# VectorE adds the value bias while it empties the projection's PSUM tiles, in place of a ScalarE copy and a GpSimd addition

**Profile.** How to read it: one execution, slowest core, us unless ns; L and a number is a source line. 1 busy time by engine, 2 the same in 40 slices (tenths; PEclk the granted TensorE clock), 3 DMA queues, 4 the chain that set the end, 5 groups by cost and what they waited for, 6 DMA issues and landing times. The chain is left out here.

```text
span 6218.8 us, 78650 instructions
## 1 busy us (share of the span) xinstructions
PE 5311.1 (85%) x25344; PEld 2720.8 (44%) x25344; DVE 3889.8 (63%) x5682; ACT 2398.8 (39%) x2772; POOL 2599.2 (42%) x1277
## 2 busy tenths in 40 slices
PE   6888888888888887999999999677769989999996
PEld 3354444444453533444443444366634444344442
DVE  5756555656556433766767767356666767777774
ACT  2424333333434251444434444444414333433343
POOL 1424242333424251555655556300014555555556
PEclk7989889999899897999999999788869989999998
DMA  4222131322222112232332332223232232313230
GB/s 124 65 62 79 50 86 41 83 64 64 69 55 82 49 35 61 71 92 70 91 90 57 87 86 70 78 85 105 78 95 69 64 83 67 93 49 89 62 86 28
DMA packets 337280, 453.15 MB, mean 73 GB/s; under 512 B 65282, under 2 KB 229506, under 8 KB 336898
## 3 DMA queue, kind: packets, MB, share of 16 engines
q1 hardware_dynamic: 336898, 448.04, 25.8%
HBM read 225.59 MB, written 68.68 MB: 47 GB/s over the span
## 5 line engine op out<-in xcount | busy, mean ns | idle before, releaser
L1300 POOL TENSOR_TENSOR L_probs<-L_probs,L_edge_t 128x1024 f32<-128x1024 f32 x768 | 1854.8, 2417 | 2307.1 <-ACT L_probs L884 2282.0
L1051 DVE TENSOR_REDUCE L_max_part<-L_small 128x1 f32<-128x512 f32 x2880 | 1865.6, 684 | 1202.1 <-PE L_small L612 1174.2
L612 PE MATMUL L_small<-L_k_stack,L_q_stack 96*128 96x512 f32 (+1 forms) x2880 | 1279.0, 499 | 261.6 <-DVE L_max_part L1051 217.4
L884 ACT ACTIVATE L_probs<-L_big 128x1024 f32<-128x1024 f32 x768 | 786.9, 1025 | 1781.2 <-PE L_big L643 1779.9
L1096 DVE TENSOR_TENSOR L_probs<-L_big,L_edge_t 128x1024 f32<-128x1024 f32 x768 | 936.6, 1220 | 356.4 <-ACT L_big L884 349.9
L643 PE MATMUL L_big<-L_q_stack,L_k_stack 98*128 98x512 f32 (+1 forms) x3072 | 1003.1, 442 | 142.1 <-DVE L_probs L1096 49.2
L612 PEld LDWEIGHTS L_small<-L_k_stack,L_q_stack 96*128 96x128 f32 (+1 forms) x2880 | 547.2, 200 | 1084.9 <-DVE L_max_part L1051 742.8
L657 PE MATMUL L_pv<-L_probs,L_v 128*32 128x512 f32 x6144 | 897.4, 659 | 0.3
L663 PE MATMUL L_rowsum<-L_probs,ones 128*32 128x512 f32 x6144 | 848.6, 626 | 0.0
L643 PEld LDWEIGHTS L_big<-L_q_stack,L_k_stack 98*128 98x128 f32 (+1 forms) x3072 | 601.1, 207 | 438.7 <-DVE L_probs L1096 129.6
L884 ACT ACTIVATE L_big<-L_big 128x1024 f32<-128x1024 f32 x768 | 783.2, 1020 | 23.8 <-PE L_big L643 23.4
(11 more groups left out here) (118 smaller groups left out, 4671.8 us busy)
## 6 DMA issues: line engine op xcount, KB each, us to landing
L_edge_t<-adj_turned SPq DMA_DIRECT2D x256, 256.0 KB, 5.1
L_q_stack<-L_split_hi SPq DMA_DIRECT2D x384, 128.0 KB, 2.4
L_k_stack<-L_split_hi SPq DMA_DIRECT2D x384, 128.0 KB, 2.4
L_adj<-in_adj SPq DMA_DIRECT2D x128, 256.0 KB, 3.1
adj_turned<-L_edge_t SPq DMA_DIRECT2D x128, 256.0 KB, 2.1
L_adj<-in_adj SPq DMA_DIRECT2D x64, 512.0 KB, 3.7
L_q_stack<-L_split_lo SPq DMA_DIRECT2D x192, 128.0 KB, 2.4
L_k_stack<-L_split_lo SPq DMA_DIRECT2D x192, 128.0 KB, 2.4
```

Source lines behind the costliest of these rows:

```text
L612: pe.matmul(tile[:, :], qs[g][0:k_max, h, c * P:(c + 1) * P], ks[g][0:k_max, h, mh * HALF:(mh + 1) * HALF], start=True, stop=True).then_in ...
L884: act.activation(out, tile[:, :], ACT.Exp).then_inc(exp_done, 1)
L1051: dve.tensor_reduce(max_part[:, h * NC + c, mh:mh + 1], tile[:, :], AX.X, ALU.max).then_inc(max_taken, 1)
L1300: pool.tensor_tensor(pr, pr, et[:, mc, None, nh * HALF:(nh + 1) * HALF].to_broadcast([P, 2, HALF]), ALU.mult).then_inc(probs_ready[0], 1)
```

**Starting point.**

| what | before |
| --- | --- |
| time, median of 3 runs | 6222.51 us (6216.61 to 6225.18) |
| profiled execution: its time, its span | 6220.56 us, 6218.8 us |
| PE busy | 5311.1 us, 85% of the span |
| DVE busy | 3889.8 us, 63% |
| ACT busy | 2398.8 us, 39% |
| POOL busy | 2599.2 us, 42% |
| POOL's bias addition (L1292) | 48 of 2362 ns, 113.4 us; idle before it, 293.1 us, all of it for ACT's copy (L872) |
| POOL's edge product (L1300) | 768 of 2417 ns; idle before it 2307.1 us, 2282.0 us of it for ACT's exponentials |
| PE's product with v (L657) | 6144 matmuls, idle before them 0.3 us |

**Reference program.**

```python
# L0, L1, L3 (L0 normalises x first; L0 and L3 project again and normalise behind it)
q = (x @ Wq + bq).reshape(B, N, H, Hd).transpose(0, 2, 1, 3)
k = (x @ Wk + bk).reshape(B, N, H, Hd).transpose(0, 2, 1, 3)
v = (x @ Wv + bv).reshape(B, N, H, Hd).transpose(0, 2, 1, 3)   # bv: what the change is about
logits = einsum('bhnd,bhmd->bhnm', q, k) / sqrt(Hd)             # + a term from the adjacency
attn = softmax(logits, axis=-1)                                 # L0: weighted by the adjacency
out = einsum('bhnm,bhmd->bhnd', attn, v)
```

**Modification.** DVE takes each value tile out of PSUM and adds the bias in one `tensor_tensor`; its semaphore `v_ready` now also releases the PSUM tile. ACT's `copy_v` and POOL's `bias_v` are removed. ACT's place between them is kept for `copy_pv`, which copies the last products of the graph. In the first graph DVE takes the tiles behind its two `split` operations. The counters of the tile ring skip two on ACT. The core of the diff:

```diff
             def project_v(b, j):
                 pe.wait_ge(xt_ready, (b + 1) * 4)
-                tile = big_slot(v_copied, b * 2 + j + 1)
+                tile = big_slot(v_ready, b * 2 + j + 1)
...
-            def copy_v(b, j):
-                act.wait_ge(v_made, b * 2 + j + 1)
-                wait_from(act, pv_done, step_no(b, 0, 0))
-                act.activation(v_sb[:, j * HC:(j + 1) * HC, :].rearrange("p c d -> p (c d)"), big_slot()[:, :], ACT.Copy
-                               ).then_inc(v_copied, 1)
...
                 if g == 1 and not last:
-                    copy_v(b + 1, 0)
+                    skip_big(2)
                 copy_pv(b, 2 * g + 1)
-                if g == 1 and not last:
-                    copy_v(b + 1, 1)
...
+            def take_v(b, j):
+                dve.wait_ge(v_made, b * 2 + j + 1)
+                wait_from(dve, pv_done, step_no(b, 0, 0))
+                dve.tensor_tensor(v_sb[:, j * HC:(j + 1) * HC, :], big_slot()[:, :].rearrange("p (c d) -> p c d", d=D),
+                                  bv_bc[:, None, :].to_broadcast([P, HC, D]), ALU.add).then_inc(v_ready, 1)
...
                 if g == 1 and not last:
-                    skip_big(2)
+                    take_v(b + 1, 0)
+                    take_v(b + 1, 1)
                     if is_l0:
                         edge_factor(b + 1, 0, NC - 1)
...
-            def bias_v(b, j):
-                pool.wait_ge(v_copied, b * 2 + j + 1)
-                part = v_sb[:, j * HC:(j + 1) * HC, :]
-                pool.tensor_tensor(part, part, rows(bv_bc), ALU.add).then_inc(v_ready, 1)
...
-                if not last:
-                    bias_v(b + 1, 0)
-                    bias_v(b + 1, 1)
```

More of the change, by code:

```diff
@@ L169, in attention_layer @@
         bias_loaded = [sem(f"bias_loaded{g}") for g in range(G)]
-        v_made, v_copied, v_ready = sem("v_made"), sem("v_copied"), sem("v_ready")
+        v_made, v_ready = sem("v_made"), sem("v_ready")
         max_scored, max_taken = sem("max_scored"), sem("max_taken")
@@ L807, in ring_readers @@
                     small_hist[:] = [(max_taken, unit_no(b, 0, MAX_UNITS - 1) + 1), (max_rows_ready, b * G + 1)]
-                    big_hist[:] = [(v_copied, b * 2 + 1), (v_copied, b * 2 + 2)]
+                    big_hist[:] = [(v_ready, b * 2 + 1), (v_ready, b * 2 + 2)]
             graph(0, True, False)
@@ L839, in skip_small, with skip_big @@
                 n_small += count
+            def skip_big(count):
+                nonlocal n_big
+                n_big += count
             def copy_adj_t(b, nh, job):
@@ L951, in _ @@
             copy_qk(0, 0, 1)
-            copy_v(0, 0)
-            copy_v(0, 1)
+            skip_big(2)
             copy_qk(0, 1, 0)
@@ L1238, in _ @@
             split(0, 0, 1)
+            take_v(0, 0)
+            take_v(0, 1)
             for what, i in prologue_jobs(is_l0):
@@ L1376, in _ @@
                     rstd(xln_mv, xln_var, xln_rstd, hf)
-            bias_v(0, 0)
-            bias_v(0, 1)
             if is_l1:
```

**Estimate beforehand.** The prediction took PE's chain at a graph's end as the limit, with ACT's copies and POOL's additions nearly all off it. It charged 2.8 us for later scores, counted no gain, and forecast 6224 us, range 6211 to 6240.

**After the run.** New time over old: 1.0059, so slower.

The changed kernel takes 6256.83 us in the median (6254.41 to 6261.41); the kernel before, timed beside it, 6220.49 us (6216.61 to 6225.18). The ratio is 1.0059, 95% interval 1.0044 to 1.0074: slower by some 36 us. The profiled execution has a span of 6259.6 us and a mean granted clock of 0.887, before 6218.8 us and 0.894.

A forecast was written before the change was run, and what follows sets the result against it.

The forecast's parts named there:

- DVE has room: At graph boundaries, VectorE stood idle 15.13 us (L3) and 10.77 us (L0) until PE had finished, so it could take the tiles.
- The later release: In L1 and L3, the next graph's second score waits for the second value tile: 14 starts 0.2 us later, 2.8 us lost.
- GpSimd's additions: At the end of a graph, the 113.4 us of bias additions on POOL were claimed to be nearly all off the path.
- The strongest way to the other side: Lower clock behind 14 boundaries, up to 3.4 us each, some 6255 us; slower by over 0.2% had chance 0.12.

**Why the prediction was wrong.**

**The main cause.** The kernel is 36 us slower mainly because the jump back of VectorE's loop now lies behind its second take of a value tile. The jump takes 3.3 us at the boundary that was followed (5238.0 to 5241.3 us), and VectorE could have gone on with the next graph 2.2 us behind the branch. A wait for the second value projection, added alone to the kernel before so that its jump comes equally late, made that kernel 0.70 per cent slower (6262.79 against 6219.91 us); moving the jump ahead of the two takes, with the operations of every engine in the same order, cut the change's loss from 0.59 to 0.17 per cent (6229.12 us). The two layers differ. In L1 the loss is all the jump's: a graph behind a jump back took 189.0 us before, 194.3 us with the change and 187.7 us with the jump moved. In L3 (201.4 us before, 204.8 us with the change) the late jump alone was enough for the loss (204.8 us), but moving it did not take the loss away (204.8 us): there the change has a second way to the same loss.

**"DVE has room" is the step that failed.** The prediction read VectorE's idle time at the boundary (15.13 us in L3, until PE had finished) as room for two operations of 1.22 us. The sum of the operations did fit. But that boundary is the one ahead of the loop's first pass, with no jump in it. At the others VectorE was idle as well (13.7 us, from 5199.5 us at one of them), but there its loop's jump has to fit in ahead of the first maximum, and before the change it was over in time: the branch was at 5197.1 us, while VectorE still worked off operations, and the next register operation at 5200.4 us. No busy share counts that jump, and the prediction has no term for it. Taking the tile of the last projection pins the jump behind it. The first maximum of a graph then began 7.2 to 9.3 us behind the start of the second projection half, in place of 5.84 us, and TensorE waited for it (1.80 us at the boundary that was followed, before 0.56 us).

**The later release: its size was right, its price by itself nothing.** The prediction charged 14 x 0.2 = 2.8 us for VectorE's 1.22 us against ScalarE's 1.02 us. The second score does start 0.2 us later (first maximum at 6.04 in place of 5.84 us where no jump stands between). With the jump ahead, VectorE copying and GpSimd adding, that lateness stayed and the kernel took 0.9989 of the time before (0.9979 to 0.9998).

**What was left out: GpSimd's relief.** GpSimd's additions were indeed off the path: the kernel before without them took 1.0008 of its time (0.9996 to 1.0020). But without them GpSimd starts its edge products earlier, and together with the takes on VectorE that costs L3 its second loss: with the jump moved, L3's graphs took 204.8 us, and 201.4 us once GpSimd added again. (L1's went the other way, from 187.7 to 190.5 us.) How it costs this is not shown. A collision was seen: the second of the earlier products began just ahead of VectorE's first edge operation, which then took 2.55 in place of 0.48 us. But the kernel before has one such operation of 2.54 us in each of these graphs, a little later, and takes 201.4 us; without the additions but with ScalarE's copies the collision was there and four of five graphs took 201.4 us; and in the changed kernel the last two of these graphs have no such collision at their start and took 204.8 us.

**The clock.** The strongest way to the other side was named as a lower clock behind the boundary, caused by the later score, at 6255 us, and 6256.83 us came out. In part it happened. The stretches of 13 us behind two boundaries in the changed kernel (columns: busy by engine, granted clock, DMA share, GB/s):

```profile
4832.10:4845.10 13.00, 11.86 (x36) 5.93 (x36) 10.41 (x16) 5.24 (x6) 7.06 (x3) 0.61 0.90 247
5034.40:5047.40 13.00, 8.74 (x24) 4.74 (x28) 10.52 (x13) 5.36 (x6) 5.46 (x3) 0.69 0.87 241
```

Before, the same stretches had 0.61 and 0.87. The first boundary has no jump back and is as it was; at the second PE was busy for 8.74 of the 13 us, before for 11.23, and the clock is lower. But the trigger that was named is not enough: with the jump moved, VectorE copying and GpSimd adding, the second score was as late as in the changed kernel and the stretches of 13 us at the same place had 0.61 to 0.74 at all five jumps of L3, before 0.87, and yet L3's graphs took 201.4 us and nothing was lost. That the time came out so near 6255 us is luck.

The clock has a part in the loss all the same. The five graphs of L1 that follow a jump back, in the kernel before, in the changed one, and with the jump moved:

```profile
2850.54:3795.64 945.10, 867.76 (x4375) 390.63 (x4371) 664.33 (x920) 391.97 (x420) 536.50 (x280) 0.94 0.29 80
2846.44:3818.16 971.72, 881.80 (x4374) 396.74 (x4371) 676.58 (x930) 383.12 (x410) 514.02 (x271) 0.91 0.29 78
2848.63:3787.14 938.51, 862.29 (x4374) 389.07 (x4370) 676.86 (x930) 382.86 (x410) 513.51 (x270) 0.95 0.29 81
```

Of the 26.6 us by which they grew, 14.0 us are PE's busy time for the same matmuls, with the granted clock down from 0.94 to 0.91: TensorE spent more of the time at the lower of its two levels, 1.2 GHz. With the jump moved both come back. So in L1, by PE's busy time, about half of what the late jump cost was PE running slower, and the rest PE standing still; in L1 and L3 together PE's busy time grew by 12.3 us of 40.3 us.

**Open.** A graph of L3 in its loop took 201.4 or 204.8 us in nearly every kernel, with little between, so small delays cost nothing or 3.4 us; and a graph of L1 grew by 5.3 us though its first maximum came only 1.4 to 2.1 us later. Across the kernels the clock goes with the length: the graphs of L3 took 201.4 us at a granted clock of 0.91 to 0.92 and 204.8 us at 0.89 to 0.90, those of L1 187.7 us at 0.95, 189.0 us at 0.94 and 194.3 us at 0.91. Whether the clock sets these lengths or follows them was not settled.

**What to carry to other kernels.**

Idle time of an engine at a loop's end is not free room as it stands: look in it, and just ahead of it, for the branch and its time to the next instruction, and ask whether new work there will hold the jump back until the engine is needed. If an operation must come last in a loop's body, try it as the first of the next pass: the order of operations stays, the jump comes early. And relieving an engine that was off the path still moves its later operations onto others'.

**What the runs showed of the hardware.**

A taken jump back took VectorE 2.8 to 5.3 us from the branch to the next register operation in the attention layers' loops, whatever the kernel, while ScalarE took 0.24 to 0.28 us and GpSimd 0.16 to 0.30 us in the same loops; in the shorter loop of L2 VectorE took 0.4 us (4276.4 to 4276.8 us). TensorE's jump took 3.4 to 4.7 us; at the boundary that was followed (5234.2 to 5237.6 us) it was hidden under the 3.72 us of matmuls of the value projection. In the 5 us around one jump (5237 to 5242 us), the view of the DMA queues of the changed kernel has

```profile
q8 instruction: 1, 0.02, 1.3%
q14 instruction: 1, 0.01, 0.4%
```

(packets, MB, share): instructions were loaded. The Trainium skill, "Runtime: NRT & Kernel Launch", section "Instruction fetch mechanics", says that a taken branch to a target outside the two blocks of instructions that an engine holds must wait for a DMA to fetch them. That instructions were loaded during the long jump agrees; whether the short jumps found their targets held, and whether the length of the loop's body makes the difference, was not tried.

VectorE's edge operation of 128x512 in SBUF took 0.41 us alone and 2.55 us when a product of GpSimd had begun 0.08 us ahead of it. The Trainium skill, "SBUF — State Buffer", section "SBUF: two separate sides", calls the port pair that the two engines share an exclusive lock, held for a whole instruction; that the operation ended 0.3 us behind GpSimd's agrees.
